# A fused GAT and attention kernel: weight loads by chunk, score vectors folded on DVE, work moved from DVE to ACT and POOL, new orders

### What does this kernel compute?

```python
def gat(x, adj, W, a):                       # W: [H,F,O], a: [H,2O]
    Wh = einsum('bnf,hfo->bhno', x, W)
    f1, f2 = Wh @ a[:, :O], Wh @ a[:, O:]    # per head
    e = leaky(f1[..., :, None] + f2[..., None, :], 0.01)
    e = where(adj > 0, e, -1e9)
    return softmax(e) @ Wh

def layer0(x, adj, ...):
    h = elu(gat(x, adj, W_heads, a_heads))   # 4 heads of 256, concatenated to 1024
    out = elu(gat(h, adj, W_out, a_out))     # 256
    y = relu(out @ w1 + b1) @ w2 + b2 + out
    return layernorm(y) * gamma + beta

def layer1(h, adj, ...):                     # 8 heads of 32
    q, k, v = h @ Wq.T + bq, h @ Wk.T + bk, h @ Wv.T + bv
    s = where(adj == 0, -inf, q @ k.T / sqrt(32))
    return (softmax(s) @ v) @ Wo.T + bo

x = layernorm(x + layer0(x, adj, ...))       # x: [64, 128, 256]
x = layernorm(x + layer1(x, adj, ...))
```

### What was edited?

- W_heads is loaded in three column chunks of 344, as `features` uses them, instead of by head; x_t in three blocks instead of two; the transposed W_heads (1 MB) is no longer loaded. The rows of a_out are a load of their own, ahead of the FFN weights.
- The score columns are computed by DVE: four matmuls with a selector spread the rows of a_heads over the partitions (`spread_a`), and 16 multiply-and-sum instructions reduce W_heads against them (`fold_heads`). The 32 small matmuls are gone. In PE's order 8 tiles of features stand ahead of the first one that needs the fold.
- The high part of x_t is made by ACT, the low part by DVE for graphs 0 and 1 and by POOL for the rest; POOL also makes one chunk of W's low part. The ring of split x_t has 4 buffers instead of 3.
- `recip3` takes the reciprocal of 8 columns, and POOL spreads it to 256 (`spread_r3`).
- ACT instead of DVE evacuates V (its bias is projected once, `project_bv`, and added to bo) and the second half of the transposed attention.
- The first FFN product is made for one graph at a time instead of for two.
- All engines have a new order, and the tiles new banks. The GAT score steps on DVE keep their two instructions under new names.

```diff
     "tensor": [
-        ("features0", (0, 4, 8, 12, 19, 24, 34, 40)),
-        ("features1", (1, 6, 10, 13, 20, 28, 38, 43)),
-        ("fold_heads", (2,)),
-        ("features2", (3, 7, 11, 15, 21, 32, 39, 44)),
-        ("scores1", (5, 9, 16, 23, 29, 35, 42, 63)),
-        ("transpose_p1", (14, 22, 27, 33, 41, 47, 52, 71)),
...
-        ("transpose_x1", (88, 89, 112, 118, 130, 134, 155, 158)),
...
+        ("warm", (0,)),
+        ("spread_a", (1,)),
+        ("features0", (2, 3, 7, 9, 30, 56, 67, 74)),
+        ("features1", (4, 5, 6, 8, 19, 24, 51, 88)),
+        ("features2", (10, 11, 13, 15, 18, 29, 32, 50)),
+        ("scores1", (12, 14, 17, 27, 31, 40, 47, 59)),
...
+        ("transpose_p1", (20, 21, 33, 39, 46, 60, 70, 87)),
...
+        ("transpose_x1", (108, 110, 126, 128, 134, 136, 152, 153)),
...
+    "vector": [
+        ("masks", (0,)),
+        ("masks_late", (1,)),
+        ("x_lo", (2, 4)),
+        ("w_lo0", (3,)),
+        ("w_lo1", (5,)),
+        ("fold_heads", (6, 7, 8, 9)),
+        ("fold_split", (10,)),
+        ("fold_out", (11, 12, 23, 24)),
+        ("lin1", (13, 15, 22, 28, 31, 40, 47, 64)),
...
+        ("recip3", (173, 192, 197, 213, 220, 228, 239, 247)),
...
     "scalar": [
...
-    "vector": [
-        ("split_x", (0, 1, 7, 9, 12, 21, 25, 27)),
-        ("masks", (2,)),
-        ("w_heads_lo", (3, 4, 5, 6)),
-        ("fold_heads_lo", (8,)),
-        ("scores1", (10, 15, 20, 28, 37, 43, 52, 70)),
...
-        ("fold_out", (14, 18, 49, 50)),
...
-        ("v_out", (156, 157, 190, 196, 238, 239, 263, 265)),
-        ("recip3", (158, 179, 207, 224, 244, 250, 264, 271)),
-        ("p3t_out1", (178, 182, 215, 228, 248, 252, 270, 273)),
...
+        ("x_hi", (0, 1, 5, 6, 12, 14, 17, 35)),
+        ("w_hi", (2, 3, 4)),
...
+        ("v_out", (129, 133, 146, 158, 173, 176, 182, 192)),
...
+        ("p3t_out1", (149, 152, 157, 166, 177, 179, 189, 191)),
...
     "gpsimd": [
...
+        ("w_lo2", (0,)),
+        ("x_lo_rest", (1, 2, 4, 5, 8, 11)),
...
+        ("spread_r3", (41, 46, 48, 50, 53, 56, 58, 61)),
...
-        R_XT, R_WH, R_E1, R_P1T, R_EM, R_E2, R_P2T, R_GAT = 3, 3, 3, 2, 3, 3, 2, 4
+        R_XT, R_WH, R_E1, R_P1T, R_EM, R_E2, R_P2T, R_GAT = 4, 3, 3, 2, 3, 3, 2, 4
...
-
-        w_in = em_all[:, 0:2, :].rearrange("p i (h t o) -> p (i h) t o", h=GH // 2, t=KT)
-        w_t = e3_all[:, 0:2, :].rearrange("p t (h f) -> p t h f", h=GH)
+        tail = sb("tail", [128, 2 * R_AT + R_Y3, F])
+        rb, at = ([tail[:, j * R_AT + i, :].rearrange("p (t n) -> p t n", n=N) for i in range(R_AT)] for j in range(2))
+        y3 = [tail[:, 2 * R_AT + i, :] for i in range(R_Y3)]
+        fin = ring("fin", R_FIN, [128, F])
+
+        w_in = e3_all[:, 0:KT, :]
         products = p3t_all[:, 0:2, :].rearrange("p i (r o) -> p (i r) o", o=F)
-        attn_in = [gt[0], gt[1], hid[0]]
-        attn_in = {k: b[:, :, :, :].rearrange("p t g n -> p t (g n)") for k, b in zip(attn_names, attn_in)}
+        attn_in = {k: tail[:, 2 * i:2 * i + 2, :] for i, k in enumerate(attn_names)}
...
-                sp.dma_start(w_t[:, t, :, :], w_heads_t[:, t, :, :]).then_inc(s_wt, 16)
-            sp.dma_start(xt[:, 2:, :, :], x_t[:, 2:, :, :]).then_inc(s_xt[1], 16)
+            def load_x(i, first, last, block):
+                sp.dma_start(xt[:, first:last, :, :], block).then_inc(s_xt[i], 16)
+
+            def load_w(c, block):
+                sp.dma_start(w_in[:, :, chunk(c)], block).then_inc(s_win[c], 16)
+
+            load_x(0, 0, 2, x_t0)
+            load_w(0, w_heads0)
+            load_x(1, 2, 4, x_t1)
+            load_w(1, w_heads1)
+            load_w(2, w_heads2)
+            load_x(2, 4, 8, x_t2)
             sp.dma_start(wout[:, :, 0:F], w_out).then_inc(s_wout, 16)
-            sp.dma_start(row[:, :, :], rows.unsqueeze(0).to_broadcast([128, 5, F])).then_inc(s_rows, 16)
+            sp.dma_start(ao_rows[:, :, :], rows_a.unsqueeze(0).to_broadcast([128, 2, F])).then_inc(s_ao, 16)
             sp.dma_start(ffn_w[:, :, :, :], w_ffn).then_inc(s_ffn, 16)
             sp.dma_start(bias[:, :, :], bias_rows.unsqueeze(0).to_broadcast([128, 2, F])).then_inc(s_bias, 16)
+            sp.dma_start(row[:, :, :], rows.unsqueeze(0).to_broadcast([128, 2, F])).then_inc(s_rows, 16)
             sp.dma_start(xn[:, :, :], x).then_inc(s_xn, 16)
...
-            def keep_warm(products):
-
-                bank = places["wh0", 0][0]
-                for _ in range(products):
-                    mm(psum[:, bank, :], ones[:, 0:128], ones[:, :], start=True, stop=True)
+            def keep_warm(_):
+
...
+            def spread_a(_):
+
+                pe.wait_ge(s_asel, 16)
+                for h in range(GH):
+                    mm(take(f"as{h}", 0), a_sel[:, 2 * F + h * N:2 * F + (h + 1) * N], a_sel[:, 0:2 * F], start=True,
+                       stop=True).then_inc(s_spread, 1)
 
             def features(g, c):
 
-                if c == 0:
-                    pe.wait_ge(s_xsplit, g + 1)
-                if g == 0:
-
-                    pe.wait_ge(s_wlo, -(-min((c + 1) * CW, HF) // F))
-                    if c == CH - 1:
-                        pe.wait_ge(*read_out("fold", 0))
...
+                if c == CH - 1:
+                    wait_once(pe, s_fold, 2)
...
-            def fold_heads(_):
-
-                pe.wait_ge(s_wt, 16 * KT)
-                pe.wait_ge(s_const_in, 16)
-                dst = take("fold", 0)
-                for k in range(KT):
-                    for h in range(GH):
-                        at_col = k * NF + 2 * h
-                        for t in range(KT):
-                            last = mm(dst[:, at_col:at_col + 2], w_t[:, t, h, k * 128:(k + 1) * 128], a_col[:, h, t, :],
-                                      start=(t == 0), stop=(t == KT - 1))
-                last.then_inc(s_foldmm, 1)
+                last.then_inc(s_whmm[c], 1)
...
-            def ffn_up(p):
-                if p == 0:
-                    pe.wait_ge(s_ffn, 16)
-                for g in (2 * p, 2 * p + 1):
...
+            def ffn_up(g):
+                wait_once(pe, s_ffn, 16)
+                pe.wait_ge(*read_out("gt", g))
+                dst = take("hid", g)[:, 0:KT * N].rearrange("p (t n) -> p t n", n=N)
                 for m in range(KT):
                     for k in range(KT):
-                        last = mm(dst[:, m, :, :], ffn_w[:, 0, k, m * 128:(m + 1) * 128], gt[p % R_GT][:, k, :, :],
+                        last = mm(dst[:, m, :], ffn_w[:, 0, k, m * 128:(m + 1) * 128], gt[g % R_GT][:, k, :],
                                   start=(k == 0), stop=(k == KT - 1))
                 last.then_inc(s_hidmm, 1)
...
+            def project_bv(_):
+
+                pe.wait_ge(s_const_in, 16)
+                pe.wait_ge(s_ffn, 16)
+                dst = take("bvo", 0)[:, 0:F]
+                for k in range(KT):
+                    last = mm(dst, bvc[:, k:k + 1].to_broadcast([128, 128]), ffn_w[:, 2, k, :], start=(k == 0),
+                              stop=(k == KT - 1))
+                last.then_inc(s_bvo, 1)
...
             def broadcast_r3(g):
-                pe.wait_ge(s_r3, g + 1)
+                pe.wait_ge(s_r3wide, g + 1)
                 dst = take("rb", g)
                 for t in range(KT):
-                    last = transpose(dst[:, t * N:(t + 1) * N],
-                                     r3[g % R_AT][:, 4 * t:4 * t + 4, :].rearrange("p h d -> p (h d)"), ident)
+                    last = transpose(dst[:, t * N:(t + 1) * N], r3_wide[g % R_AT][:, 4 * t:4 * t + 4, :].rearrange("p h d -> p (h d)"),
+                                     ident)
                 last.then_inc(s_rbmm, 1)
...
+            def w_high(c):
+                act.wait_ge(s_win[c], 16)
+                activation(w_hi[:, :, chunk(c)], w_in[:, :, chunk(c)], ACT.Copy).then_inc(s_whi[c], 1)
+
+            def x_high(g):
+                act.wait_ge(s_xt[0 if g < 2 else 1 if g < 4 else 2], 16)
+                for c in range(CH):
+                    wait(act, s_whmm[c], g - R_XT + 1)
+                activation(xt_hi[g % R_XT][:, :, :], xt[:, g, :, :], ACT.Copy).then_inc(s_xhi, 1)
...
+            def v_out(g):
+                act.wait_ge(s_vmm, g + 1)
+                wait(act, s_atmm, g - R_V + 1)
+                activation(v[g % R_V][:, :], tile("v", g)[:, 0:F], ACT.Copy).then_inc(bank_of("v", g), 1)
...
-            def p3t_out0(g):
-                act.wait_ge(s_p3tmm, 2 * g + 1)
-                if g < 2:
-
-                    act.wait_ge(s_foldout, 4)
+            def p3t_out(g, half):
+                act.wait_ge(s_p3tmm[half], g + 1)
+                wait_once(act, s_foldout, 4)
                 wait(act, s_atmm, g - R_P3T + 1)
-                activation(p3t[g % R_P3T][:, 0:4, :], split_tile("p3t0", g, 4), ACT.Copy).then_inc(bank_of("p3t0", g), 1)
+                activation(p3t[g % R_P3T][:, 4 * half:4 * half + 4, :], split_tile(f"p3t{half}", g, 4),
```

(263 more changed lines are left out.)

202 lines of the change are left out of this document (80 added, 122 removed), and 149 rows, old and new, of tables (BANKS, PROGRAM).

### Where does the old version spend its time?

One profiled execution on the slowest core, in us unless ns is written; L12 is line 12 of the kernel. 1 busy time (PEld: TensorE's weight loads), 2 busy tenths in 40 slices (PEclk: granted clock), 3 DMA queues, 4 the chain that ended last, 5 costly groups with the idle time before them and its releaser, 6 DMA issues.

```text
span 204.1 us, 4488 instructions; the slowest of 8 cores (198.1 to 204.1 us)
## 1 busy us (share of the span) xinstructions
PE 168.9 (83%) x1182; PEld 143.6 (70%) x1182; DVE 141.1 (69%) x373; ACT 103.2 (51%) x360; POOL 36.9 (18%) x55
## 2 busy tenths in 40 slices
PE   6419899699969999999998997986999499866760
PEld 2119899599959988888886885875778368745530
DVE  0372019999989945255888357999669967768863
ACT  2041016258958297249365553757372807457700
POOL 0000003900430000020142123342403212101102
PEclk9955559969999999999999999999999969999996
DMA  5899885000000000000000000000000000000001
GB/s 73 175 377 273 219 224 207 0 2 0 3 0 2 0 5 0 0 3 0 0 5 2 0 0 3 3 0 5 0 27 3 26 3 27 18 12 26 0 29 53
DMA packets 4664, 9.21 MB, mean 45 GB/s; under 512 B 416, under 2 KB 2720, under 8 KB 4512
## 3 DMA queue, kind: packets, MB, share of 16 engines
q1 hardware_dynamic: 4352, 8.78, 15.0%
q10 hardware_dynamic: 288, 0.14, 0.4%
HBM read 7.88 MB, written 1.05 MB: 44 GB/s over the span
## 4 chain that ended last, share of the span: by engine, by line
PE 53%; DVE 18%; issue 15%; ACT 5%; DMA 5%; DVEq 1%; POOL 1%; POOLq 0%; SPq 0%; ACTq 0%
PE psum L480 11%; PE psum L468 5%; DMA em_all<-w_heads 5%; PE psum L423 4%; PE psum L437 3%; PE psum L425 3%; PE psum L424 3%; DVE stats L934 3%; PE psum L524 3%; PE psum L515 3%; ACT e_all L763 3%; PE psum L615 3%; PE psum L456 2%; DVE r L999 2%; PE psum L495 2%
## 5 line engine op out<-in xcount | busy, mean ns | idle before, releaser
L480 PE MATMUL psum<-wout,em_all 128*128 128x258 f32 x128 | 30.2, 382 | 0.2 <-DVE em_all L899 0.2
L763 ACT ACTIVATE e_all<-psum,nb 128x128 f32<-128x128 f32 x64 | 22.6, 387 | 10.7 <-DVE nb L992 10.7
L1080 POOL TENSOR_TENSOR rstd<-ve,neg_half 128x1 f32<-128x1 f32 x24 | 14.2, 592 | 65.0 <-DVE ve L942 65.0
L480 PEld LDWEIGHTS psum<-wout,em_all 128*128 128x128 f32 x128 | 23.4, 190 | 3.4 <-issue 0.4
L423 PE MATMUL psum<-w_hi,xt_lo 128*128 128x344 f32 x48 | 18.1, 376 | 8.2 <-DVE w_lo L821 7.3
L468 PE MATMUL psum<-p1t,wh 128*128 128x128 f32 x128 | 17.3, 285 | 0.0
L468 PEld LDWEIGHTS psum<-p1t,wh 128*128 128x128 f32 x128 | 16.4, 201 | 0.8 <-issue 0.6
L425 PE MATMUL psum<-w_hi,xt_hi 128*128 128x344 f32 x48 | 16.9, 352 | 0.0
L424 PE MATMUL psum<-w_lo,xt_hi 128*128 128x344 f32 x48 | 16.8, 351 | 0.0
L653 ACT ACTIVATE wh<-psum 128x344 f32<-128x344 f32 x24 | 10.4, 453 | 12.4 <-PE psum L425 12.1
L423 PEld LDWEIGHTS psum<-w_hi,xt_lo 128*128 128x128 f32 x48 | 10.3, 214 | 9.0 <-issue 9.0
(11 more groups left out here) (122 smaller groups left out, 408.7 us busy)
## 6 DMA issues: line engine op xcount, KB each, us to landing
em_all<-w_heads SPq DMA_DIRECT2D x4, 256.0 KB, 9.5
e_all<-w_heads_t SPq DMA_DIRECT2D x2, 512.0 KB, 8.1
wout<-w_out SPq DMA_DIRECT2D x1, 1024.0 KB, 14.8
xn<-x SPq DMA_DIRECT2D x1, 1024.0 KB, 19.0
out<-fin SPq DMA_DIRECT2D x8, 128.0 KB, 1.7
xt<-x_t SPq DMA_DIRECT2D x1, 768.0 KB, 11.1
ffn_w<-w_ffn SPq DMA_DIRECT2D x1, 768.0 KB, 15.9
row<-rows SPq DMA_DIRECT2D x1, 640.0 KB, 16.8
```

The source lines that it names most:

```text
L480: last = mm(dst, em[g % R_EM][:, t, :], wout[:, t, :], start=(t == 0), stop=(t == HT - 1))
L763: last = activation(e3[g % R_E3][:, i, :], tile(f"sc{r}", g)[:, t * N:(t + 1) * N], ACT.Exp, bias=nb3[g][:, i:i + 1], accum_out=sum3[g][:, ...
L1080: P.tensor_tensor(rstd[i][g][:, :], ve[i][g][:, :], neg_half[:, :], ALU.pow).then_inc(s_rstd[i], 1)
```

### What were the times without the change?

| | |
|---|---|
| time, median of 2 runs | 206.56 us (205.3 to 207.81) |
| profiled execution | 205.65 us, span 204.1 us (core 3; cores 198.1 to 204.1) |
| PE busy | 168.9 us (83%), 1182 instructions |
| weight loads of PE | 143.6 us (70%) |
| DVE busy | 141.1 us (69%), 373 |
| ACT busy | 103.2 us (51%), 360 |
| POOL busy | 36.9 us (18%), 55 |
| mean granted clock of core 3 | 0.925 |
| DMA | 9.21 MB, most of it ahead of 35 us |

### Faster or slower?

Faster: a run takes 13.8% less time than it did.

The kernel after takes 178.09 us (median of 11 runs) against 206.53 us (10 runs): a ratio of 0.862, 95% interval 0.858 to 0.866, 28.4 us less. The forecast was 191.5 us, 186 to 198.

The account below looks back on a forecast made before the run. The prediction took PE to bound the kernel once it has work, with time lost at both ends. Its terms, 2.5 + 6.6 + 0.8 + 1.6 + 2 + 3.5 - 2 = 15 us, gave 191.5 us, range 186 to 198.

Parts of the forecast that it names:

- the fold: At the start, the small fold matmuls leave PE: 6.6 us saved.
- the relief of DVE: Narrow reciprocal and evacuations leave DVE: 2 us less in the middle (36 to 155 us), 3.5 us in the tail.
- the term of 2 us for work added on PE and for waits of the new orders: On PE, a cost of 2 us: projection of bv, waits of new orders, POOL's slower low parts, a fuller ACT.
- hand-over: At the start, the passage through ACT and DVE after the fold matmuls goes: 0.8 us saved.
- the clock: At the start, less work is left for PE at the low clock: 1.6 us saved.
- the earlier start: First chunk needs 608 KB of loads instead of 768, so PE's features start about 2.5 us earlier.
- the spread keeps most of the latency: The reciprocal falls from 1749 ns to a few hundred, but spreading it on POOL keeps most of the latency.
- The fold on DVE: At the start, 16 DVE instructions priced at 552 ns, 8.8 us plus reads, end near 20 us.
- the eight tiles ahead of it: Eight feature tiles on PE, about 13 us at the low clock, cover the fold on DVE.
- The rival, POOL too slow with the low parts: Late fold and slow POOL stall PE early, ACT's evacuations stretch the tail: 211 us; chance of slower 0.02.

### Why was the prediction wrong?

**The main cause.** The kernel gained 28.4 us where the prediction had 15, because the rest of the change, beside the fold and the relief of DVE, took idle time from PE. That rest is the new orders of the engines and the new banks, with some smaller things: loads by chunk, low parts of x on POOL, ACT making the high parts, the FFN per graph, one semaphore for each part of a tile where one counted all. The step that failed is the term of 2 us for work added on PE and for waits of the new orders. It booked the new orders as a cost, and the banks at nothing. By groups of the prediction's terms: the fold with its hand-over and the clock gave 6.6 us where 9.0 were forecast, the relief 8.8 where 5.5 were, and the earlier start with the rest 12.8 where 0.5 were (2.5 less 2).

The run that shows it is the kernel before with its 32 fold matmuls taken out (its scores are then other numbers, and V's bias is left out) and with DVE relieved, but with the rest as it was. It took 190.91 us, by the ratios 12.8 us more than the kernel after. About 2 of these are the earlier start, which the prediction had as a term of its own. Both kernels keep PE busy for 161 us and DVE for 123; the difference between their spans, 189.1 and 177.9 us, is idle time of PE (27.9 against 16.6 us), over half of it between 36 and 155 us (8.5 against 2.5). Behind 36 us it is 9.3 us of idle time in all. In the middle PE waited 3.2 us for the first softmaxes, 1.8 for a normalised x and 1.3 for the second half of the transposed attention; in the kernel after no wait there is over 0.5 us.

Orders and banks were not run apart from the smaller things, so the gain is shown for the group. That the orders are the most of it is an inference from where the idle time went. That the run came to 190.91 us and the forecast was 191.5 says nothing for the forecast: it had counted the earlier start and the cost of the new orders, which this run doesn't have.

**What should have been read.** The prediction took PE's idle time in the kernel before from the totals, 9.4 us between 36 and 155 us and 15.7 behind that, and let a relieved DVE take 2 and 3.5 us of it. Two things are to be read there. Of the 15.7 us, 5.9 come after PE's last matmul, which ends at 198.2 of 204.1 us, and are out of reach of an order; the other 19 us of the 25 are pauses between matmuls, in a kernel whose engines take their steps in a fixed order, so a new order could reach them. In the kernel after PE is busy for 15.83 of the 16.2 us from 155 to 171.2, and nearly all of the 5.9 us that it is idle there come behind that. A range whose lower end was 186 us left no room for this.

**The relief of DVE, taken as 5.5 us.** Right in mechanism, too small. The relief is the reciprocal over 8 columns, spread to 256 by POOL, and the two evacuations (copies out of PSUM) on ACT. Alone in the kernel before it gave 8.8 us, and putting DVE's work back into the kernel after cost 12.2 us by the ratios; the reciprocal over 256 columns, put back alone, cost 8.0 us. The place was not the forecast one either: in the kernel before with the relief alone, PE's idle time fell by 0.5 us between 36 and 155 us, where 2 were forecast, and by 6.4 behind that, where 3.5 were.

The wide reciprocal took DVE 1749 ns, the one over 8 columns 197 ns, and POOL's copy 423 ns. From the start of the reciprocal to the end of the copy it was 0.8 us for five of the eight graphs, 1.5 or 1.6 for two and 3.9 for the first, where POOL came late. So the prediction's remark that the spread keeps most of the latency did not hold for most graphs. In the kernel before PE waited 2.9 us for this reciprocal, 2.6 for the normalisation and 2.0 for the second evacuation; in the kernel after it waits for none of them. For the evacuation the move to ACT was not enough: with the relief alone PE waited 2.0 us for ACT instead.

**The fold, taken as 6.6 us and 0.8 of hand-over.** Taking the fold matmuls and their load out of the kernel before gave 6.6 us, within an interval of 4 to 9. The fold on DVE cost nothing that PE saw: it ended at 20.5 us, as forecast near 20, and PE came to the first tile that needs it at 21.4. The margin was thin, as the eight tiles ahead of it took 9.4 us and not the 13 that were forecast for the low clock. The hand-over of 0.8 us was not measured by itself.

**The earlier start (2.5 us) and the clock (1.6 us).** The features began at 12.05 us instead of 14.59, as forecast; their first tile waits for 256 and 344 KB of loads, 600 in all, and not 608. The granted clock rose to 1.00 at about 16 us, where before it stood at 0.50 until 30; two tiles of features instead of four, and no fold, ran at the low one. Behind PE's gap it fell to 0.50 again from 33 to 36 us, for two more tiles; in the kernel before it did so from 40 to 43.5 us. No run sets the 1.6 us apart.

**The rival, POOL too slow with the low parts.** The prediction's way to a slower kernel had PE stall early because POOL delivers the low parts of x too slowly. The stall happened and cost little. POOL's first addition of beta waited until 31.2 us for the load of x, with the low part of graph 4 behind it, and PE stood still for 5.3 us on the slowest core. With the additions moved behind the low parts the ratio to before was 0.861, against 0.862: PE then waits 2.8 us for DVE's first softmaxes. These runs leave room for 3 to 4 us, but not for the 5 to 7 that the gap and the low clock behind it would be.

### What carries over to other kernels?

Where engines follow fixed orders, ask of a reordering what idle time the busiest engine has left in each stage, and leave out what comes behind its last instruction. The rest is the upper end of what a new order can win; price the order as an unknown up to it, not as a cost. Here that was 19 us behind 36 us, and 16.3 of them went, to the relief and the rest of the change together. Sum up the priced parts and let the range reach from there down to the busy time that cannot go. A wait seen in the trace (5.3 us here) is worth only what is left when the next engine's wait behind it takes over.

### What did the runs show of the hardware?

DVE instructions with two inputs in SBUF took over twice as long beside POOL's. The timeline of DVE and of POOL in the kernel after:

```profile
11.04 0.87 DVE L838 TENSOR_TENSOR w_lo<-e_all,w_hi 128x688 fp32r<-128x688 f32 x1
...
12.16 2.29 DVE L838 TENSOR_TENSOR w_lo<-e_all,w_hi 128x688 fp32r<-128x688 f32 x1
14.37 0.41 DVE L870 SCALAR_TENSOR_TENSOR p3t_all<-e_all,psum 128x256 f32<-128x256 f32 x1
```

```profile
11.88 1.83 POOL L1095 TENSOR_TENSOR w_lo<-e_all,w_hi 128x672 fp32r<-128x672 f32 x1 [11.19 <-ACT w_hi L663]
13.68 2.06 POOL L1090 TENSOR_TENSOR xt_lo<-xt,xt_hi 128x256 fp32r<-128x256 f32 x2
```

The same subtraction took 0.87 us with POOL idle for nearly all of it and 2.29 us beside it. In the kernel before the folding of a_out's columns took 0.95 us an instruction while POOL added beta without a pause (34.1 to 41.1 us) and 0.41 us after that:

```profile
35.92 0.95 DVE L858 SCALAR_TENSOR_TENSOR p3t_all<-wout,row 128x256 f32<-128x256 f32 x1
...
41.31 0.41 DVE L858 SCALAR_TENSOR_TENSOR p3t_all<-wout,row 128x256 f32<-128x256 f32 x1
```

So the mean of 552 ns from which the prediction priced the fold was a mix of the two; in the kernel after, with one input in PSUM, each took 411 ns, 5.5 us for all 16 instead of the 8.8 forecast. The first four of them ran beside POOL's subtractions, which lasted until 15.7 us, and took no longer than the others. The Trainium skill, GPSIMD Engine Reference, section Specifications, says that GpSimd's SBUF interfaces are shared with VectorE and that the two contend where a VectorE instruction has two SBUF inputs; the traces agree: with two SBUF inputs 0.95 us beside POOL against 0.41, and with one of the inputs in PSUM 0.41 us beside POOL too.

The clock fell while PE was busy. In the kernel after PE ran 12 matmuls of 512 columns up to 6.4 us and then the 4-partition matmuls of the spread without a gap until 11.0 us; the granted clock was 1.00 from 8 to 9 us and 0.52 from 9 to 10:

```profile
8.00:9.00 1.00, 1.00 (x3) 0.37 (x2) 0.41 (x4) 0.00 (x0) 0.00 (x0) 1.00 0.85 227
9.00:10.00 1.00, 1.00 (x3) 0.33 (x1) 0.78 (x5) 0.35 (x1) 0.00 (x0) 0.52 0.96 283
```

It was 0.50 until 15 us and 1.00 from 16, after the features had run since 12.05 us. No run here tells whether the 4 partitions of the spread's matmuls or something else made it fall.
